# Seven gathered chunks shared by a group's four tiles, and a search and two rankings of VectorE moved

## The chip, the cores and the metric

The kernel runs on one NeuronCore of one Trainium2 chip. The metric is the device time of one execution in microseconds. The engines are TensorE (PE in the profile), VectorE (DVE), ScalarE (ACT), GpSimd (POOL) and the queue of SyncE (SP).

## What is computed

One graph-attention layer behind a layer norm, for 4096 nodes of 256 features and a 0/1 adjacency matrix of 4096 x 4096 (int32, 64 MB) in which about four entries of a row are set:

```python
h = jnp.maximum(_layernorm(x, axis=-1), 0.0)
neib_att = jnp.tanh(neigh @ Wn1 + bn1) @ Wn2 + bn2
value = neigh @ Wv + bv
x_att = jnp.tanh(h @ Wx1 + bx1) @ Wx2 + bx2
ws = jnp.einsum('nh,mh->nm', x_att, neib_att)
ws = jax.nn.leaky_relu(ws, negative_slope=0.01)
ws = jnp.where(adj > 0, ws, jnp.float32(NEG_BIG))
ws = jax.nn.softmax(ws, axis=1)
out = x + jnp.concatenate([h @ Wfx + bfx, ws @ value], axis=1)
```

## The kernel before, in words

The adjacency is so sparse that the kernel never makes the 4096 x 4096 scores. It makes a table in HBM with a row of `value` (128 numbers) and hidden features (32 numbers) for each neighbour, finds for each node the neighbours that are set, and gathers their table rows by indirect DMA. A dense path stands behind it for inputs that do not fit; it does not run here.

The 4096 rows are 8 groups of 4 tiles of 128 rows (G = 8, R = 4). For each tile ScalarE reads 2 MB of adjacency as bf16 (`read_adj`, L794) and TensorE packs the column numbers of set entries (`search`, L590 and L592); VectorE takes the largest 8 of each quarter (`cells`, L972), ranks them (`rank`, L985 to L997) and turns them into indices (`decode`, L1009 to L1029). A node's first J = 3 neighbours are its own gathers: 4 x 3 = 12 indirect DMAs for a group, one table row for each of 128 nodes (L460). Neighbours from the fourth on ("extra") are packed together: a running sum over the nodes (`place_extra`, L603) gives each node its first slot, and `extra_places` (L1035 to L1045) writes 0/1 matrices `pick` that say which node owns which slot. In the kernel before, each tile has CH = 2 chunks of 128 slots of its own, so a group has E = 8 chunks and 8 more indirect DMAs (`others`, L469).

Four sets of small f32 matmuls carry data between nodes and slots, one matmul for each chunk: `pick_extra` (L613, to psPick), `spread_scores` (L623, to psSpread), `give_back` (L631, to psBack) and `mix` (L641, to psMix). The profile counts two instructions for each. ScalarE makes the transposed matrices `pickT` in `extra_rows` (L854, L856).

All engines run hand-written orders over i = -1 .. 7. Pass i finishes group i (scores, softmax, sum) and searches group f = i + 2. I call such a pass a loop, and its top the first instruction of `extra_places` on VectorE (L1035). VectorE's order in a loop: extra_places(i+1), cells, own_scores(i), extra_index(i+1), softmax_in(i), cells, softmax_out(i), own_sum(i), shifts, rank and decode of the first two tiles, left_half, cells, weigh_extra(i), moments, cells, result(i), rank, keep_q, decode of the last two tiles. `shifts` (L952) feeds ScalarE's `normalise` (L822); on ScalarE a `read_adj` and then `tanh_hid` (L829) stand behind that. TensorE's order at a loop's end: `mix`, `turn_tx` (L570, waits for tanh_hid), `make_q`, `search`, `turn_x`, and then `place_extra` of the next loop, for which VectorE's next top waits.

TensorE also runs `warm_up` and `keep_warm` matmuls whose results nobody reads. GpSimd gathers group after group, each half of a group's own gathers when its `decode` is done (L1028) and the shared ones when `xindex` (L1062) is. The stores of all groups stand on SP behind the last adjacency load.

## Time and profile before

| | |
|---|---|
| median of 3 runs | 308.13 us (307.49 to 308.25) |
| the profiled execution: its time, its span | 308.61 us, 306.9 us |
| busy share PE / DVE / ACT / POOL | 81 / 70 / 59 / 63 % |
| mean granted clock of TensorE | 0.844 of full |
| chain that ended last | DVE 35%, PE 29%, DMA 11%, ACT 9%, POOL 7% |

The time is 1.7 us longer than the span, which runs from the first to the last instruction. Busy shares are averages over stages. The chain that ended last follows each step back to what released it.

### The profile page before, as it was taken

The numbers are of one execution on the slowest core, as the hardware profiler recorded it, in microseconds if no ns is written. First come the engines' busy times: TensorE is split into PE (matmuls) and PEld (weight loads), VectorE is DVE, ScalarE is ACT, GpSimd is POOL, SyncE is SP. The second block draws the span as 40 slices with busy tenths as digits, with TensorE's granted clock in tenths as the row PEclk, the third lists the DMA queues.
The fourth block names the chain that finished last, engine by engine and source line by source line (L and its number), as shares of the span: only waits on it lengthen the run. The fifth ranks groups of instructions, "written<-read, shape, count | busy, mean of one in ns | idle before, by whom it ended". The sixth has DMA issues, their size and how long they took to land.

```text
span 306.9 us, 4386 instructions
## 1 busy us (share of the span) xinstructions
PE 247.9 (81%) x1274; PEld 167.6 (55%) x1274; DVE 215.4 (70%) x991; ACT 181.1 (59%) x217; POOL 193.5 (63%) x204
## 2 busy tenths in 40 slices
PE   3997667699488969896999988978997897697493
PEld 3994343274136645564655756654674665365272
DVE  3354551874828797869857998889797979866253
ACT  1117657839968775877559859869885970050000
POOL 6365153377756768675675688777778777778300
PEclk9999789758959695969576999699789959979869
DMA  7999999999999998988888899799989931412202
GB/s 281 414 381 405 354 428 395 436 399 407 399 412 414 397 382 338 336 359 316 313 325 307 292 339 383 288 372 363 413 318 324 379 134 41 125 49 48 89 1 77
DMA packets 17437, 93.86 MB, mean 306 GB/s; under 512 B 4480, under 2 KB 6942, under 8 KB 13312
## 3 DMA queue, kind: packets, MB, share of 16 engines
q1 hardware_dynamic: 7632, 77.84, 64.3%
q0 software_dynamic: 7712, 10.69, 11.0%
q10 hardware_dynamic: 2064, 4.99, 4.3%
q8 instruction: 12, 0.20, 0.3%
q14 instruction: 17, 0.14, 0.1%
HBM read 89.12 MB, written 6.82 MB: 313 GB/s over the span
## 4 chain that ended last, share of the span: by engine, by line
DVE 35%; PE 29%; DMA 11%; ACT 9%; POOL 7%; issue 5%; SPq 1%; POOLq 0%; DVEq 0%; ACTq 0%
DMA adjt<-adj 8%; PE psS L592 8%; ACT bitsall L794 7%; PE psO L623 7%; DVE xall L1121 6%; DVE cand L972 5%; PE psO L641 5%; POOL colsall L460 4%; POOL colsall L469 3%; DVE pick L1045 3%; PE psT L537 3%; DVE colsall L1132 2%; DMA table<-bitsall 2%; DVE passed L1041 2%; PE psT L574 1%
## 5 line engine op out<-in xcount | busy, mean ns | idle before, releaser
L460 POOL DMA_INDIRECT colsall<-table,index x96 | 103.4, 1077 | 54.0 <-DVE index L1028 27.3
L794 ACT ACTIVATE bitsall<-adjt 128x4096 bf16<-128x4096 int32 x32 | 115.4, 3607 | 6.3 <-DMA adjt<-adj 6.3
L469 POOL DMA_INDIRECT colsall<-table,xindex x64 | 65.6, 1024 | 24.2 <-issue 17.9
L592 PE MATMUL psS<-bitsall,bitdiag 128*128 128x512 bf16 x256 | 79.3, 466 | 0.0
L592 PEld LDWEIGHTS psS<-bitsall,bitdiag 128*128 128x128 bf16 x256 | 26.2, 113 | 42.9 <-issue 28.4
L972 DVE MAX8 cand<-psS 128x8 f32<-128x128 f32 x128 | 28.2, 281 | 21.7 <-PE psS L592 21.7
L1121 DVE SCALAR_TENSOR_TENSOR xall<-colsall,pnorm,xall 128x128 f32<-128x128 f32 x96 | 26.1, 345 | 0.3
L564 PEld LDWEIGHTS psW<-wide_all,rowsT 128*128 128x128 f32 x128 | 21.1, 215 | 1.9 <-issue 1.3
L564 PE MATMUL psW<-wide_all,rowsT 128*128 128x160 f32 x128 | 22.1, 323 | 0.0
L590 PE MATMUL psS<-colcode,ones 1*128 1x512 f16 x32 | 14.7, 459 | 8.9 <-ACT bitsall L794 8.9
L613 PE MATMUL psE<-pk,pick 128*128 128x47 f32 x128 | 17.4, 305 | 5.5 <-DVE pick L1045 5.5
L613 PEld LDWEIGHTS psE<-pk,pick 128*128 128x128 f32 x128 | 16.7, 209 | 9.3 <-DVE pick L1045 8.9
L822 ACT ACTIVATE hgrp<-xall,shift,rstd 128x256 f32<-128x256 f32 x32 | 16.6, 587 | 4.5 <-DVE shift L952 4.5
L623 PE MATMUL psO<-spread,taball 128*128 128x13 f32 x64 | 12.6, 340 | 6.7 <-DVE spread L1083 6.7
L836 ACT ACTIVATE txT<-psT 128x128 f32<-128x128 f32 x8 | 2.2, 278 | 26.2 <-PE psT L570 26.2
L804 ACT ACTIVATE rowsT<-psT 128x1024 f32<-128x1024 f32 x8 | 8.2, 1025 | 14.8 <-PE psT L537 14.8
L860 ACT ACTIVATE prob<-leak 128x64 f32<-128x64 f32 x8 | 2.0, 254 | 24.9 <-DVE leak L1100 24.9
L623 PEld LDWEIGHTS psO<-spread,taball 128*128 128x128 f32 x64 | 12.2, 292 | 7.5 <-DVE spread L1083 7.5
L631 PEld LDWEIGHTS psO<-pnorm,pick 128*128 128x128 f32 x128 | 15.3, 193 | 1.5 <-DVE pnorm L1109 1.1
L547 PE MATMUL psW<-wide_all,colsall 128*128 128x160 f32 x64 | 11.6, 345 | 5.2 <-DMA colsall<-neighT 5.2
L641 PE MATMUL psO<-colsall,pickT 128*128 128x128 f32 x64 | 8.9, 297 | 7.8 <-DVE colsall L1132 7.8
L659 PE MATMUL psS<-bitsall,bitdiag 128*128 128x512 bf16 x53 | 15.2, 439 | 0.0
(152 smaller groups left out, 426.4 us busy)
## 6 DMA issues: line engine op xcount, KB each, us to landing
adjt<-adj SPq DMA_DIRECT2D x32, 2048.0 KB, 9.6
xall<-x SPq DMA_DIRECT2D x8, 512.0 KB, 13.3
out<-xall SPq DMA_DIRECT2D x8, 512.0 KB, 10.9
colsall<-neighT ACTq DMA_DIRECT2D x4, 512.0 KB, 7.8
colsall<-neighT SPq DMA_DIRECT2D x4, 512.0 KB, 9.2
colsall<-table,index POOLq DMA_INDIRECT x96
colsall<-table,xindex POOLq DMA_INDIRECT x64
table<-bitsall ACTq DMA_DIRECT2D x3, 320.0 KB, 11.8
```

The source lines that it names most:

```text
L460: nc.gpsimd.indirect_dma_start(cols[b][:, r, j, :], None, table[:, :], bass.IndirectOffsetOnAxis(ap=index[g % 2][:, r, j:j + 1], axis=0), ...
L469: nc.gpsimd.indirect_dma_start(cols[b][:, e // CH, J + e % CH, :], None, table[:, :], bass.IndirectOffsetOnAxis(ap=xindex[:, e:e + 1], axi ...
L564: last = nc.tensor.matmul(psW[:, o:o + TW], rowsT[g % 2][:, k, r * P:(r + 1) * P], wide_w["x"][:, k, :], start=False, stop=r % 2 == 1 and ...
L592: last = nc.tensor.matmul(psS[b][:], bitdiag[:, k, :], bits[c][:, k * CELL:(k + 1) * CELL], start=False, stop=k == NK - 1)
L613: last = nc.tensor.matmul(psPick[:, e, :], pick[g % 2][:, r, c * P:(c + 1) * P], pk[:, R * g + r, 0:PKW], start=True, stop=True)
L623: last = nc.tensor.matmul(psSpread[:, e // CH, :], pickT[g % 2][:, e, :], spread[:, e, :], start=e % CH == 0, stop=e % CH == CH - 1)
L631: last = nc.tensor.matmul(psBack[:, e, :], pick[g % 2][:, r, c * P:(c + 1) * P], pnorm[:, r, J:RANKS], start=True, stop=True)
L641: last = nc.tensor.matmul(psMix[:, r, :], pickT[g % 2][:, e, :], cols[b][:, r, J + c, 0:DO], start=c == 0, stop=c == CH - 1)
L794: nc.scalar.activation(bits[t % NB], adjt[t % NA][:], ACT.Relu, accum_out=adjsum[:, t:t + 1]).then_inc(adj_read, 1)
L822: nc.scalar.activation(hgrp[:, r, :], xall[:, t, :], ACT.Relu, scale=rstd[:, t:t + 1], bias=shift[:, t:t + 1]).then_inc(h_ready, 1)
L972: nc.vector.max(cand[:, r, 8 * s:8 * s + 8], psS[t % 2][:, s * w:(s + 1) * w]).then_inc(cells_kept, 1)
L1121: nc.vector.scalar_tensor_tensor(xr, cols[b][:, r, j, 0:DO], pnorm[:, r, j:j + 1], xr, ALU.mult, ALU.add).then_inc(own_added, 1)
```

## The change

The slots of the four tiles of a group now lie in one row of 7 x 128 = 896 slots. Tile r has the window of W = 224 slots from 224 r on. These windows do not end on a chunk's border: tiles 0 and 3 touch 2 chunks, tiles 1 and 2 touch 3, so there are 10 pairs of a tile and a chunk (`PAIRS`). A chunk that two tiles share is summed over both in PSUM. A group has 7 shared indirect DMAs in place of 8, and each of the four sets of matmuls has 10 in place of 8; `extra_rows` has 10 Square steps and a Relu over 1280 in place of 1024 elements. On VectorE every operation on slots is 7/8 as wide, and `extra_places` has one small addition more.

```diff
@@ -35,8 +35,19 @@
     RANKS = 16
     J = 3
     X = RANKS - J
-    CH = 2
-    E = R * CH
+    E = 7
+    W = E * P // R
+    CHUNKS = [(W * r // P, (W * (r + 1) - 1) // P + 1) for r in range(R)]
+    OF = [[r for r in range(R) if CHUNKS[r][0] <= c < CHUNKS[r][1]] for c in range(E)]
+    PAIRS = [(r, c) for c in range(E) for r in OF[c]]
+    NP = len(PAIRS)
+
+    WIN = [0]
+    for r in range(1, R):
+        WIN.append(WIN[-1] + W + max(P * CHUNKS[r - 1][1] - W * r, W * r - P * CHUNKS[r][0]))
+    LP = WIN[-1] + W
+    GAPS = [(WIN[r] + W, WIN[r + 1]) for r in range(R - 1)]
+    PICK = [[WIN[r] - W * r + P * c for c in range(E)] for r in range(R)]
...
                     for e in range(E):
                         if g == G - 1 and e == E - 2:
                             pool.sem_inc(last_rows, 1)
-                        nc.gpsimd.indirect_dma_start(cols[b][:, e // CH, J + e % CH, :], None, table[:, :],
+                        nc.gpsimd.indirect_dma_start(chunk[b][:, e, :], None, table[:, :],
                                                      bass.IndirectOffsetOnAxis(ap=xindex[:, e:e + 1], axis=0),
                                                      bounds_check=bound, oob_is_err=False).then_inc(xgathered[b], 16)
...
+            count_up(colno[:], W, 0)
+            count_up(rowno[:], 2 * P, 1)
             count_up(colid[:], 1, 0, 1)
-            nc.gpsimd.iota(negslot[:], pattern=[[P, CH], [-1, X]], base=0, channel_multiplier=0,
+            count_up(tileplace[:], R, 0, 0, W)
+            for p0, p1 in GAPS:
+                nc.gpsimd.memset(pickall[:, :, p0:p1], 0.0).then_inc(consts_ready, 1)
+            nc.gpsimd.iota(negslot[:], pattern=[[P, E], [-1, X]], base=0, channel_multiplier=0,
...
                     pe.wait_ge(result_ready, g)
-                for e in range(E):
-                    last = nc.tensor.matmul(psSpread[:, e // CH, :], pickT[g % 2][:, e, :], spread[:, e, :],
-                                            start=e % CH == 0, stop=e % CH == CH - 1)
+                for r in range(R):
+                    c0, c1 = CHUNKS[r]
+                    for c in range(c0, c1):
+                        last = nc.tensor.matmul(psSpread[:, r, :], pickT[g % 2][:, PAIRS.index((r, c)), :], spread[:, c, :],
+                                                start=c == c0, stop=c == c1 - 1)
                 last.then_inc(spread_made, 1)
...
-                                            start=True, stop=True)
+                for r, c in PAIRS:
+                    o = PICK[r][c]
+                    last = nc.tensor.matmul(psBack[:, c, :], pick[g % 2][:, o:o + P], pnorm[:, r, J:RANKS],
+                                            start=r == OF[c][0], stop=r == OF[c][-1])
...
@@ -850,9 +873,10 @@
                     for j in (6, 7):
                         act.wait_ge(table_stored[j], 16)
 
-                for e in range(E):
-                    nc.scalar.activation(pickT[b][:, e, :], rowno[:], ACT.Square, bias=got[b][:, e, PKR:PKR + 1]).then_inc(away_from, 1)
-                act.wait_ge(away_from, E * (g + 1))
+                for n, (r, c) in enumerate(PAIRS):
+                    nc.scalar.activation(pickT[b][:, n, :], rowno[:, P * (r % 2):P * (r % 2 + 1)], ACT.Square,
+                                         bias=got[b][:, c, PKR:PKR + 1]).then_inc(away_from, 1)
+                act.wait_ge(away_from, NP * (g + 1))
                 nc.scalar.activation(pickT[b], pickT[b], ACT.Relu, bias=1.0, scale=-1.0).then_inc(pickT_ready, 1)
...
@@ -1032,17 +1056,19 @@
             def extra_places(g):
                 b = g % 2
                 dve.wait_ge(start_made, g + 1)
-                nc.vector.tensor_copy(pk[:, tiles(g), PKS], psStart).then_inc(start_copied, 1)
-                nc.vector.tensor_tensor(ends[:, tiles(g)], psStart, extra[:], ALU.add).then_inc(ends_ready, 1)
-                dve.wait_ge(ends_ready, g + 1)
                 if g > 0:
                     dve.wait_ge(pick_ready, R * g)
+                nc.vector.tensor_copy(start[:], psStart).then_inc(start_copied, 1)
+                nc.vector.tensor_tensor(ends[:, tiles(g)], psStart, extra[:], ALU.add).then_inc(ends_ready, 1)
+                nc.vector.tensor_tensor(pk[:, tiles(g), PKS], psStart, tileplace[:], ALU.add).then_inc(start_copied, 1)
+                dve.wait_ge(ends_ready, g + 1)
                 for r in range(R):
                     nc.vector.tensor_scalar(passed[:, r, :], colno[:], ends[:, R * g + r:R * g + r + 1], None,
                                             ALU.is_ge).then_inc(passed_ready, 1)
+                dve.wait_ge(start_copied, 2 * (g + 1))
                 for r in range(R):
                     dve.wait_ge(passed_ready, R * g + r + 1)
-                    nc.vector.scalar_tensor_tensor(pick[b][:, r, :], colno[:], pk[:, R * g + r, PKS:PKS + 1], passed[:, r, :],
+                    nc.vector.scalar_tensor_tensor(pick[b][:, WIN[r]:WIN[r] + W], colno[:], start[:, r:r + 1], passed[:, r, :],
                                                    ALU.is_ge, ALU.subtract).then_inc(pick_ready, 1)
 
...
-                theirs = cols[b][:, :, J:J + CH, 0:DO]
-                nc.vector.tensor_tensor(theirs, theirs, xprob[:].rearrange("p (r c) -> p r c", c=CH).unsqueeze(3).to_broadcast([P, R, CH, DO]),
+                theirs = chunk[b][:, :, 0:DO]
+                nc.vector.tensor_tensor(theirs, theirs, xprob[:].unsqueeze(2).to_broadcast([P, E, DO]),
                                         ALU.mult).then_inc(xweighted, 1)
...
@@ -1211,20 +1233,21 @@
                     own_scores(i)
                 if exists(i + 1):
                     extra_index(i + 1)
+                if exists(f):
+                    cells(R * f + 1)
                 if exists(i):
                     softmax_in(i)
                 if exists(f):
-                    cells(R * f + 1)
+                    rank(f, 0)
                 if exists(i):
                     softmax_out(i)
+                if exists(f):
+                    decode(f, 0)
                 if exists(i):
                     own_sum(i, range(J if i < G - 1 else J - 1))
                 if exists(i + 3):
                     shifts(i + 3)
                 if exists(f):
-                    if len(PARTS[f]) > 1:
-                        rank(f, 0)
-                        decode(f, 0)
                     left_half(f)
                     cells(R * f + 2)
                 if exists(i):
@@ -1237,16 +1260,17 @@
                     moments(i + 5)
                 if exists(f):
                     cells(R * f + 3)
+                if exists(f):
+                    rank(f, len(PARTS[f]) - 1)
                 if exists(i):
                     result(i)
                 if exists(f):
-                    rank(f, len(PARTS[f]) - 1)
                     keep_q(f)
                     decode(f, len(PARTS[f]) - 1)
```

The matmuls of `pick_extra` and `mix` change as those of `give_back` and `spread_scores` do. Buffers are laid out anew for this (`pickall` with three short gaps of zeros, `chunk` behind the own rows in `colsall`), and `vsum` and `bias_rest` lie in `pickT0`.

What moves on VectorE is shown at three places, before and after: two of loop i = 3, one at the end of loop i = 2 (all loops from i = 0 to 5 are alike there). First the wait for `spread_scores`. Before, in program order (xindex is the last result of `extra_index`, the first score and what follows is `softmax_in`, the MAX into cand is `cells` of tile 4f + 1):

```order
L1062 TENSOR_SCALAR xindex<-xsum 128x8
L1091 TENSOR_TENSOR score<-psO,pk 128x4x13
L1094 SCALAR_TENSOR_TENSOR leak<-score 128x64
L1096 TENSOR_TENSOR leak<-leak,unmask 128x64
L1098 TENSOR_REDUCE smax<-leak 128x4
L1100 TENSOR_TENSOR leak<-leak,smax 128x64
L972 MAX cand<-psS 128x8 x4
L1105 TENSOR_REDUCE zsum<-prob 128x4
```

And in the changed kernel:

```order
L1086 TENSOR_SCALAR xindex<-xsum 128x7
L996 MAX cand<-psS 128x8 x4
L1113 TENSOR_TENSOR score<-psO,pk 128x4x13
L1116 SCALAR_TENSOR_TENSOR leak<-score 128x64
L1118 TENSOR_TENSOR leak<-leak,unmask 128x64
L1120 TENSOR_REDUCE smax<-leak 128x4
L1122 TENSOR_TENSOR leak<-leak,smax 128x64
L1009 TENSOR_SCALAR topbits<-cand 128x64
L1011 TENSOR_TENSOR cand<-cand,topbits 128x2x32
```

The `cells` now stand ahead of the score that waits for TensorE, and the first ranking (topbits and what follows, seven rows with ten instructions) stands where `cells` stood, while ScalarE takes the exponential.

Second, the place of `shifts`, whose shift is what ScalarE's `normalise` waits for. Before (pnorm ends `softmax_out`, xall with x12 is `own_sum`, topbits begins the first ranking):

```order
L1109 TENSOR_TENSOR pnorm<-prob,zinv 128x64
L1121 SCALAR_TENSOR_TENSOR xall<-colsall,pnorm,xall 128x128 x12
L952 SCALAR_TENSOR_TENSOR shift<-meanvar,rstd 128x4
L985 TENSOR_SCALAR topbits<-cand 128x64
L987 TENSOR_TENSOR cand<-cand,topbits 128x2x32
L985 TENSOR_SCALAR topbits<-cand 128x64
```

And in the changed kernel (the rows from place to pk end the first `decode`, xall<-psW is `left_half`):

```order
L1047 SCALAR_TENSOR_TENSOR place<-codeband,coden 128x32
L1049 TENSOR_SCALAR extra<-count 128x2
L1052 TENSOR_TENSOR index<-place,away 128x32
L1053 TENSOR_SCALAR pk<-place 128x2x13
L1143 SCALAR_TENSOR_TENSOR xall<-colsall,pnorm,xall 128x128 x12
L976 SCALAR_TENSOR_TENSOR shift<-meanvar,rstd 128x4
L983 TENSOR_TENSOR xall<-psW,xall 128x4x128
```

The first ranking and decode stood behind the shift and now stand ahead of `own_sum` and of the shift.

Third, the end of the loop, where the sum of TensorE's `mix` is added (xall<-psO, in `result`). Before (cand is `cells` of tile 4f + 3, topbits to code the second ranking, pk<-psT is `keep_q`):

```order
L972 MAX cand<-psS 128x8 x4
L1139 TENSOR_TENSOR xall<-psO,xall 128x4x128
L985 TENSOR_SCALAR topbits<-cand 128x64
L987 TENSOR_TENSOR cand<-cand,topbits 128x2x32
L985 TENSOR_SCALAR topbits<-cand 128x64
L987 TENSOR_TENSOR cand<-cand,topbits 128x2x32
L991 MAX code<-cand 128x8 x2
L994 MATCH_REPLACE cand<-code,cand 128x96 x2
L997 MAX code<-cand 128x8 x2
L963 COPY pk<-psT 128x4x33
L1009 TENSOR_SCALAR codebits<-code 128x32
```

And in the changed kernel:

```order
L996 MAX cand<-psS 128x8 x4
L1009 TENSOR_SCALAR topbits<-cand 128x64
L1011 TENSOR_TENSOR cand<-cand,topbits 128x2x32
L1009 TENSOR_SCALAR topbits<-cand 128x64
L1011 TENSOR_TENSOR cand<-cand,topbits 128x2x32
L1015 MAX code<-cand 128x8 x2
L1018 MATCH_REPLACE cand<-code,cand 128x96 x2
L1021 MAX code<-cand 128x8 x2
L1161 TENSOR_TENSOR xall<-psO,xall 128x4x128
L987 COPY pk<-psT 128x4x33
L1033 TENSOR_SCALAR codebits<-code 128x32
```

The second ranking now stands ahead of the result; `keep_q` follows the result at once.

## Rows read from the trace of the kernel before

**Rows 1.** The page's costliest groups, columns as in its heading: GpSimd's two gathers.
```profile
L460 POOL DMA_INDIRECT colsall<-table,index x96 | 103.4, 1077 | 54.0 <-DVE index L1028 27.3
...
L469 POOL DMA_INDIRECT colsall<-table,xindex x64 | 65.6, 1024 | 24.2 <-issue 17.9
```
**Rows 2.** Timeline of GpSimd: start us, us, instruction, idle before it in brackets.
```profile
175.02 0.99 POOL L460 DMA_INDIRECT colsall<-table,index  x1 [1.43 <-DVE index L1028]
...
285.81 1.00 POOL L469 DMA_INDIRECT colsall<-table,xindex  x1 [0.30 <-issue]
```
**Rows 3.** What VectorE waited for: us in total, times, longest us.
```profile
DVE score L1091 <- PE psO L623: 15.0, 8, 3.6
...
DVE xall L1139 <- PE psO L641: 8.3, 7, 2.1
```
**Rows 4.** Timeline of all engines, the loop from 211.39 to 238.88 us.
```profile
211.39 0.17 DVE L1035 COPY pk<-psE 128x4 f32<-128x4 f32 x1 [0.21 <-PE psE L603]
...
216.71 2.44 ACT L854 ACTIVATE taball<-rowno,got 128x128 f32<-128x128 f16 x8
...
216.86 2.58 PE L623 MATMUL psO<-spread,pickT 128*128 128x13 f32 x16 [0.70 <-DVE spread L1083]
...
219.48 0.21 DVE L1091 TENSOR_TENSOR score<-psO,pk 128x52 f32<-128x52 f32 x1 [1.51 <-PE psO L623]
...
220.64 0.88 DVE L972 MAX8 cand<-psS 128x8 f32<-128x128 f32 x4
...
225.33 0.15 DVE L952 SCALAR_TENSOR_TENSOR shift<-meanvar,rstd 128x4 f32<-128x4 f32 x1
...
229.09 0.69 DVE L959 TENSOR_TENSOR xall<-psW,xall 128x512 f32<-128x512 f32 x1
...
231.10 0.26 ACT L829 ACTIVATE tx<-psW 128x128 f32<-128x128 f32 x1
...
232.34 2.05 PE L641 MATMUL psO<-colsall,pickT 128*128 128x128 f32 x16 [1.85 <-DVE colsall L1132]
...
234.23 0.27 PE L570 MATMUL psT<-ident,tx 128*128 128x128 f32 x1
...
238.88 0.17 DVE L1035 COPY pk<-psE 128x4 f32<-128x4 f32 x1 [0.21 <-PE psE L603]
```
**Rows 5.** Groups of VectorE by form: busy us, mean ns of one, idle before.
```profile
L1045 DVE SCALAR_TENSOR_TENSOR pick<-colno,pk,passed 128x256 f32<-128x256 f16 x32 | 13.3, 475 | 0.0
```
**Rows 6.** Timeline of TensorE in the loops at 58, 93 and 124 us.
```profile
62.74 3.49 PE L613 MATMUL psE<-pk,pick 128*128 128x47 f32 x16
...
114.46 2.78 PE L641 MATMUL psO<-colsall,pickT 128*128 128x128 f32 x16 [2.60 <-DVE colsall L1132]
...
145.56 3.14 PE L641 MATMUL psO<-colsall,taball 128*128 128x128 f32 x16 [2.66 <-DVE colsall L1132]
```
**Rows 7.** Timeline of VectorE where the loops of 92.79, 123.93 and 156.66 us begin.
```profile
92.79 0.17 DVE L1035 COPY pk<-psE 128x4 f32<-128x4 f32 x1 [3.46 <-PE psE L603]
...
123.93 0.17 DVE L1035 COPY pk<-psE 128x4 f32<-128x4 f32 x1 [2.49 <-PE psE L603]
...
156.66 0.17 DVE L1035 COPY pk<-psE 128x4 f32<-128x4 f32 x1 [3.76 <-PE psE L603]
```
**Rows 8.** A stretch of 1 us: length, PE busy, granted clock, DMA share, GB/s.
```profile
147.00:148.00 1.00, 1.00 (x6) 0.50 1.13 475
```
**Rows 9.** Timeline of all engines from the last group on.
```profile
265.68 0.19 DVE L1028 TENSOR_TENSOR index<-place,away 128x32 uint32<-128x32 f32 x1
...
266.00 0.17 DVE L1035 COPY pk<-psE 128x4 f32<-128x4 f32 x1
...
288.42 0.42 DVE L1075 TENSOR_TENSOR prodx<-colsall,got 128x256 f32<-128x256 f32 x1 [3.88 <-DMA colsall<-table,xindex]
...
289.98 3.59 PE L623 MATMUL psO<-spread,taball 128*128 128x13 f32 x16 [4.56 <-DVE spread L1083]
...
302.50 0.69 DVE L1139 TENSOR_TENSOR xall<-psO,xall 128x512 f32<-128x512 f32 x1 [1.04 <-PE psO L641]
```

More of the change, by code:

```diff
@@ L353, in preln_gnn @@
         pe_gate, dve_gate = sem("pe_gate"), sem("dve_gate")
-        NPC = 11
+        NPC = 12 + len(GAPS)
         def tiles(g):
@@ L628, in give_back @@
                 pe.wait_ge(pnorm_ready, g + 1)
-                for e in range(E):
-                    r, c = e // CH, e % CH
-                    last = nc.tensor.matmul(psBack[:, e, :], pick[g % 2][:, r, c * P:(c + 1) * P], pnorm[:, r, J:RANKS],
-                                            start=True, stop=True)
+                for r, c in PAIRS:
+                    o = PICK[r][c]
+                    last = nc.tensor.matmul(psBack[:, c, :], pick[g % 2][:, o:o + P], pnorm[:, r, J:RANKS],
+                                            start=r == OF[c][0], stop=r == OF[c][-1])
                 last.then_inc(back_made, 1)
@@ L638, in mix @@
                 pe.wait_ge(backx_ready, g + 1)
-                for e in range(E):
-                    r, c = e // CH, e % CH
-                    last = nc.tensor.matmul(psMix[:, r, :], pickT[g % 2][:, e, :], cols[b][:, r, J + c, 0:DO],
-                                            start=c == 0, stop=c == CH - 1)
+                for r in range(R):
+                    c0, c1 = CHUNKS[r]
+                    for c in range(c0, c1):
+                        last = nc.tensor.matmul(psMix[:, r, :], pickT[g % 2][:, PAIRS.index((r, c)), :], chunk[b][:, c, 0:DO],
+                                                start=c == c0, stop=c == c1 - 1)
                 last.then_inc(mixed, 1)
```

54 lines of the change are left out of this document (26 added, 28 removed).

## Prediction

> **What bounds the kernel now.** I read first which engine waits for whom. VectorE's two large waits of every loop are for TensorE: at the score behind `spread_scores` and at the result behind `mix`, 15.0 and 8.3 us in all [rows 3]. The timeline of one late loop shows how the two engines hand work to each other [rows 4]: VectorE waits 1.51 us for spread (until 219.48), TensorE then 1.85 us for VectorE's weighted rows (until 232.34), and from the start of `mix` to the next top the chain is TensorE's: 238.88 - 232.34 = 6.54 us. The loop lasts 238.88 - 211.39 = 27.49 us.
>
> GpSimd looks idle for a third of the span, but the timeline of its queue says otherwise for the second half: its last real wait ends at 175.02 and its last gather starts at 285.81 [rows 2]. In between stand the 80 gathers of groups 4 to 7, (285.81 + 1.00 - 175.02) / 80 = 1.40 us each, two small power operations included. The issuing itself takes 1.0 to 1.1 us [rows 1]. So at the end two things are nearly tied: GpSimd's queue, and the loops of VectorE and TensorE. Of group 7, the last index is written at 265.68 and the top comes at 266.00; from there the last 6 own and the 8 shared gathers run to 286.8 and land by 288.42 [rows 2, 9].
>
> The early loops are longer: tops at 92.79, 123.93, 156.66 [rows 7], so 31.14 and 32.73 us. In both, TensorE stood 2.60 and 2.66 us before `mix`, and `mix` took 2.78 and 3.14 us [rows 6] against 2.05 in the late loop [rows 4]. A stretch inside shows the granted clock at 0.50, the level of 1.2 GHz [rows 8]. From `mix` to the next top these two loops take 123.93 - 114.46 = 9.47 and 156.66 - 145.56 = 11.10 us, not 6.54. There the clock fell behind the stand before `mix`; with the stand of 1.85 us it did not.
>
> **The change, part by part.** I give times from a loop's top.
>
> *GpSimd* loses one gather of 20 in each group: 1.40 us each. If it alone set the end, groups 4 to 7 would give 5.6 us.
>
> *TensorE* gets 2 matmuls (4 instructions) more in each of four sets. `mix` shows 2.05/16 = 0.13 us for an instruction at full clock, 3.14/16 = 0.20 at the slow one [rows 4, 6]. So each set grows by 0.5 to 0.8 us, whether it streams 128 columns or 13: spread took 2.58 us for 16 of 13 columns [rows 4]. The Trainium skill (TensorE: Matmul & The Clock Gate, Back-to-back issue gap) gives a matmul of 1 to 64 columns some 60 cycles; by that the 12 added instructions of the three narrow sets would cost only some 0.3 us a loop. The rows show about five times that, because each matmul here also loads 128 columns of f32 weights, and I take the rows.
>
> *ScalarE* gets 2 Square steps more, 2.44/8 = 0.31 us each [rows 4], and a wider Relu; I take 0.9 us a loop (bounds 0.6 and 1.2). In the late loops this lies before the exponential, which now has the first ranking to hide behind. Without that cover it would cost up to 0.9 us.
>
> *VectorE* works on 7/8 of the width: `pick` took 4 x 0.475 us [rows 5], so 0.2 us less at most; with the other slot operations and one small addition more I take 0.3 us a loop less (bounds 0 and 0.5).
>
> *The moved search and rankings.* In the late loop the spread starts at about +5.3 and ends not at +8.1 (219.48) but at +8.6. `cells` (0.8 us, at 220.64 [rows 4]) now lies inside this wait and is no longer behind it. The first ranking and decode, 229.09 - 225.4 = 3.7 us [rows 4], move ahead of own_sum, left_half and weigh_extra. The sum to the start of `mix` holds the same work: 20.95 + 0.5 - 0.8 - 0.2 = +20.45. The second ranking (about 2.4 us of VectorE) fills the wait for `mix`; what is queued behind it, the result, is wanted by nobody soon.
>
> But `shifts` now stands behind ranking and decode: 13.94 + 0.5 - 0.8 + 3.7 = +17.3 in place of +13.94 [rows 4]. Queued behind it on ScalarE are `normalise`, a `read_adj` and `tanh_hid`: from shift to tanh 231.10 - 225.33 = 5.77 us. The tanh was done at +20.0 with some 2.9 us to spare before `turn_tx` (234.23, +22.84). Now it starts at +23.1, and `turn_tx` at +23.4, while `mix` would be done at +22.9. From `turn_tx` to the top is 238.88 - 234.23 = 4.65 us. So a late loop takes 28.0 us: **0.5 to 0.6 longer than now**, although VectorE's waits are filled. Where a stall goes: from VectorE's score and result to TensorE's wait for tanh. If spread runs wholly at full clock (+7.8), the loop takes 27.2.
>
> The loops, one by one:
> - i = -1: the 20 instructions of pick at the slow clock, 3.49/16 x 4 = 0.87 us [rows 6], then ScalarE's 0.9, both on the chain that goes on through `read_adj`: **+1.7**.
> - i = 0 and 1: the same work as in the late loop, and TensorE's stand before `mix` shrinks. Its own work up to there grows by 1.5 us or more, and VectorE comes 0.5 us earlier and no longer late by a slow spread followed by `cells`. I get 1.2 to 1.3 us for the stand, less than the 1.85 after which the clock held. Then each takes some 28.0 to 28.7 us, I take 28.5: -2.6 and -4.2, **-6.8**.
> - i = 2, 3, 4: tops 156.66 to 238.88, 82.22 us in three loops [rows 4, 7]; with 28.0 each **+1.8**.
> - i = 5: no `read_adj` and no normalise stand in ScalarE's way. VectorE's chain: `mix` at +20.45, then cells 0.8, ranking 2.4, result, keep_q and decode some 2.0, place 0.25: 25.9 against 266.00 - 238.88 = 27.12: **-1.2**.
> - i = 6: from the top to the last group's prodx now 288.42 - 266.00 = 22.42 us, which waits 3.88 us for the gathers [rows 9]. One gather less and the index 0.4 us earlier give 20.6 at most; VectorE itself, whose waits for got, spread, exponential, give-back and mix all grow, comes at +20.2. **-2.2** (bounds -1.4 and -2.6).
> - the end: from prodx to the last result four things grow: spread 3.59/16 x 4 = 0.9 [rows 9], give-back 0.45, mix 0.5, less 0.15 on VectorE: **+1.7**.
>
> Sum: 1.7 - 6.8 + 1.8 - 1.2 - 2.2 + 1.7 = -5.0. The profiled execution took 308.61 us, 0.5 over the median of 308.13. 308.6 - 5.0 = 303.6 in its terms, 303.1 against the median. The early gain is the least sure; I say **303.5**.
>
> **The rivals.**
> *The clock still falls behind `mix` in the early loops.* Then they give nothing, and each longer `mix` costs 0.8 more: -6.8 becomes about +1.5, the sum +3.3, the time 311.5 us, slower. For it: the added matmuls are short and load weights more than they stream, and the waits at `turn_tx` are new. Against it: the stand itself is shorter than any after which it fell. It decides where the two loops together give less than 1.8 us. If one of the two falls, the time is about 307.5. A fall that is new in a late loop costs 3 to 4.5 us, by the 9.47 and 11.10 against 6.54. I give both early ones 0.15, one early or one or two new late falls 0.22.
>
> *GpSimd's queue is what counts.* Then the end moves with 4 x 1.40 us, less the 1.7 of the end: 308.6 - 3.9 = 304.7. Against it: after the change GpSimd needs 19 x 1.40 = 26.6 us a group and the loops 28, so it waits again. Chance 0.10, and its time lies by my own.
>
> *ScalarE is not late.* Spread is at full clock or the wait at tanh is covered: 27.2 in the late loops and 27.5 in the early ones, -4.4 more: 299 to 300. Chance 0.15.
>
> *The change does not do what it says:* VectorE's waits at score and result stay as they are, since TensorE's sets are longer and the stall moves. Then only GpSimd's gather and the end count: 308 to 309. Chance 0.08.
>
> My own case keeps 0.30, with its own range 301 to 306.
>
> **How the numbers follow.** A change under 0.3% can't be told from none here. Faster come: my case 0.30, GpSimd's 0.10, ScalarE's 0.15, and about half of the one-fall cases, 0.11: 0.66. Within 0.3%: 0.04 of the one-fall cases and most of the last, 0.06: 0.10. Slower: 0.15 + 0.07 and a rest of 0.02: 0.24. The range goes from 299.5 (ScalarE on time) to 310.5, which leaves out most of the case in which the clock falls twice.
>
> **What would show it in the profile after.** Each step has its row: `cells` and the ranking ahead of pnorm with the wait at the score near 1 us; the wait at the result gone; `got` waited for by VectorE, some 0.4 us, as new; TensorE's `turn_tx` waiting for ScalarE's tanh about 0.5 us in loops 2 to 4, and ScalarE no longer waiting at txT 3 us but hardly at all; the stand before `mix` near 1.2 us, and a granted clock of 1.00 from `mix` to the top in all loops; tops 28 us apart; GpSimd waiting for indices again after 175 us; the last gathers ending near 280. I am wrong if the clock is at 0.50 behind `mix`, if ScalarE has the tanh done before `mix` ends (then the shift is not late), or if the first loop's +1.7 is taken up by something else there.

## The result and the profile after

The changed kernel takes 297.79 us (297.13 to 300.37, 4 runs) against 307.82 us (307.49 to 308.25, 4 runs) beside it: ratio 0.972, interval 0.9665 to 0.9775. It is faster by 10 us, where I had said 4.6, and the time lies below my range. Its profiled execution took 297.89 us. Executions of one kernel differ by several per cent here, so a ratio leaves out, on both sides, those more than 1.5% above the fastest of their kernel; the profile of the kernel before, of 308.61 us, is of such a slow execution.

The page of the changed kernel, its chain and two of its costliest groups (columns as in [rows 1]):

```profile
PE 35%; DVE 26%; ACT 17%; DMA 16%; issue 4%; SPq 1%; DVEq 0%; ACTq 0%
...
L485 POOL DMA_INDIRECT colsall<-table,xindex x56 | 58.5, 1045 | 20.5 <-issue 16.0
```

GpSimd has 8 gathers less. In the chain, TensorE now has the first place, where VectorE had it before with the same 35%. ScalarE and the DMA have 33% together, where they had 20%: the adjacency loads and `read_adj` now matter more. The waits of the changed kernel:

```profile
ACT hgrp L845 <- DVE shift L976: 15.9, 5, 3.5
...
DVE score L1113 <- PE psO L645: 11.0, 8, 2.4
...
DVE xall L1161 <- PE psO L664: 5.4, 2, 3.9
...
DVE slot L1079 <- ACT got L865: 3.0, 7, 1.1
```

And the last two of these waits as they were before:

```profile
ACT hgrp L822 <- DVE shift L952: 4.5, 5, 0.9
...
DVE slot L1053 <- ACT got L842: 0.6, 1, 0.6
```

Against [rows 3] the score's wait has shrunk from 15.0 to 11.0 us and the result's from 8.3 to 5.4, all that is left of it in the last two loops. The wait of ScalarE's `normalise` for the shift and VectorE's for ScalarE's `got` have grown.

The timeline of the changed kernel, the loop from 118.65 us (before: the loop from 123.93 us in [rows 7]):

```profile
118.65 0.16 DVE L1061 COPY start<-psE 128x4 f32<-128x4 f32 x1 [0.72 <-PE psE L623]
...
123.88 3.47 PE L645 MATMUL psO<-spread,taball 128*128 128x13 f32 x20 [0.18 <-DVE spread L1105]
...
127.38 0.21 DVE L1113 TENSOR_TENSOR score<-psO,pk 128x52 f32<-128x52 f32 x1 [1.28 <-PE psO L645]
...
135.73 0.18 DVE L976 SCALAR_TENSOR_TENSOR shift<-meanvar,rstd 128x4 f32<-128x4 f32 x1
...
135.94 2.07 ACT L845 ACTIVATE hgrp<-xall,shift,rstd 128x256 f32<-128x256 f32 x4 [3.41 <-DVE shift L976]
...
138.92 2.50 PE L664 MATMUL psO<-colsall,taball 128*128 128x128 f32 x20 [0.53 <-DVE colsall L1154]
...
141.83 0.33 PE L590 MATMUL psT<-ident,tx 128*128 128x128 f32 x1 [0.41 <-ACT tx L852]
```

`mix` starts 20.3 us behind the top after a stand of 0.53 us, and takes 2.50/20 = 0.125 us an instruction. The shift comes at +17.1, and TensorE's `turn_tx` waits 0.41 us for the tanh behind it and starts at +23.2. The prediction had +20.45, +17.3 and +23.4. From `mix` to the next top (the windows view: length, busy of PE, PEld, DVE, ACT, POOL, granted clock, DMA share, GB/s) the first two loops show, after the change:

```profile
111.04:118.65 7.61, 6.83 (x44) 4.92 (x44) 6.68 (x38) 6.76 (x7) 6.28 (x7) 1.00 0.89 340
138.92:146.53 7.61, 6.83 (x44) 4.92 (x44) 6.69 (x39) 6.77 (x7) 4.34 (x5) 1.00 0.81 297
```

and before it:

```profile
114.46:123.93 9.47, 9.10 (x40) 5.79 (x40) 6.44 (x38) 3.90 (x4) 7.75 (x8) 0.64 0.90 334
145.56:156.66 11.10, 10.73 (x40) 7.04 (x40) 6.44 (x39) 3.91 (x4) 7.78 (x8) 0.54 0.86 315
```

TensorE has more instructions there now and needs less time: the clock holds at 1.00. GpSimd after the change, from 175 us on:

```profile
228.97 0.99 POOL L476 DMA_INDIRECT colsall<-table,index  x1 [1.50 <-DVE index L1052]
...
255.74 1.00 POOL L476 DMA_INDIRECT colsall<-table,index  x1 [1.23 <-DVE index L1052]
...
272.11 1.48 POOL L485 DMA_INDIRECT colsall<-table,xindex  x1 [0.31 <-issue]
```

It waits for indices again, and its last gather starts at 272.11 us, 13.7 earlier than in [rows 2]. The end of the changed kernel, all engines:

```profile
278.25 0.39 DVE L1099 TENSOR_TENSOR prodx<-colsall,got 128x224 f32<-128x224 f32 x1
...
279.74 2.41 PE L645 MATMUL psO<-spread,taball 128*128 128x13 f32 x20 [0.52 <-DVE spread L1105]
...
291.98 0.69 DVE L1161 TENSOR_TENSOR xall<-psO,xall 128x512 f32<-128x512 f32 x1 [1.49 <-PE psO L664]
```

Unlike in [rows 9] the last prodx waits for no transfer, and the last spread runs at full clock. By parts, from the tops of VectorE in both profiles (us):

| part | before | after | difference | predicted |
|---|---|---|---|---|
| up to the first top | 58.07 | 57.83 | -0.2 | 0 |
| i = -1 | 34.72 | 33.03 | -1.7 | +1.7 |
| i = 0 and 1 | 31.14, 32.73 | 27.79, 27.88 | -8.2 | -6.8 |
| i = 2, 3, 4 | 82.22 in all | 28.47, 26.64, 28.71 | +1.6 | +1.8 |
| i = 5 | 27.12 | 25.25 | -1.9 | -1.2 |
| i = 6, top to prodx | 22.42 | 22.65 | +0.2 | -2.2 |
| prodx to last result | 14.77 | 14.42 | -0.35 | +1.7 |
| sum | | | -10.5 | -5.0 |

### The profile page after: what moved, and what is told of

The parts are those of the page before. It is cut to its first block, busy times and chain, and to the rows that moved or that the text cites. A ratio compares the mean times of both kernels' runs of the same rounds, so it can differ in the third digit from the quotient of the medians.

```text
span 296.2 us, 4670 instructions
## 1 busy us (share of the span) xinstructions
PE 253.8 (86%) x1402; PEld 178.5 (60%) x1402; DVE 216.3 (73%) x999; ACT 187.2 (63%) x233; POOL 187.3 (63%) x200
## 4 chain that ended last, share of the span: by engine, by line
PE 35%; DVE 26%; ACT 17%; DMA 16%; issue 4%; SPq 1%; DVEq 0%; ACTq 0%
DMA adjt<-adj 14%; ACT bitsall L817 14%; PE psO L645 9%; PE psS L612 8%; DVE xall L1143 5%; PE psS L682 3%; DVE pickall L1071 3%; PE psO L653 3%; PE psO L664 3%; ACT hgrp L845 3%; PE psT L557 2%; DMA table<-bitsall 2%; DVE passed L1066 2%; DVE cand L996 2%; PE psS L610 1%
## 5 line engine op out<-in xcount | busy, mean ns | idle before, releaser
L612 PE MATMUL psS<-bitsall,bitdiag 128*128 128x512 bf16 x256 | 76.5, 453 | 0.0
L485 POOL DMA_INDIRECT colsall<-table,xindex x56 | 58.5, 1045 | 20.5 <-issue 16.0
L633 PEld LDWEIGHTS psE<-pk,pickall 128*128 128x128 f32 x160 | 18.5, 192 | 8.5 <-DVE pickall L1071 8.5
L633 PE MATMUL psE<-pk,pickall 128*128 128x47 f32 x160 | 19.4, 289 | 4.5 <-DVE pickall L1071 4.4
L610 PE MATMUL psS<-colcode,ones 1*128 1x512 f16 x32 | 13.8, 433 | 10.7 <-ACT bitsall L817 10.7
L653 PEld LDWEIGHTS psO<-pnorm,pickall 128*128 128x128 f32 x160 | 21.0, 210 | 0.8 <-DVE pnorm L1131 0.4
L653 PE MATMUL psO<-pnorm,pickall 128*128 128x13 f32 x160 | 20.4, 269 | 0.0
L682 PE MATMUL psS<-bitsall,bitdiag 128*128 128x512 bf16 x53 | 16.7, 472 | 0.0
L645 PE MATMUL psO<-spread,pickT 128*128 128x13 f32 x80 | 15.0, 333 | 0.5 <-DVE spread L1105 0.5
L645 PEld LDWEIGHTS psO<-spread,pickT 128*128 128x128 f32 x80 | 14.7, 284 | 0.9 <-DVE spread L1105 0.9
L567 PEld LDWEIGHTS psW<-wide_all,colsall 128*128 128x128 f32 x64 | 10.7, 222 | 5.3 <-DMA wide_all<-wide 5.3
L827 ACT ACTIVATE rowsT<-psT 128x1024 f32<-128x1024 f32 x8 | 8.2, 1024 | 8.8 <-PE psT L557 8.8
```

What stands on the lines that cost most here:

```text
L485: nc.gpsimd.indirect_dma_start(chunk[b][:, e, :], None, table[:, :], bass.IndirectOffsetOnAxis(ap=xindex[:, e:e + 1], axis=0), bounds_chec ...
L612: last = nc.tensor.matmul(psS[b][:], bitdiag[:, k, :], bits[c][:, k * CELL:(k + 1) * CELL], start=False, stop=k == NK - 1)
L633: last = nc.tensor.matmul(psPick[:, c, :], pick[g % 2][:, o:o + P], pk[:, R * g + r, 0:PKW], start=r == OF[c][0], stop=r == OF[c][-1])
L645: last = nc.tensor.matmul(psSpread[:, r, :], pickT[g % 2][:, PAIRS.index((r, c)), :], spread[:, c, :], start=c == c0, stop=c == c1 - 1)
L653: last = nc.tensor.matmul(psBack[:, c, :], pick[g % 2][:, o:o + P], pnorm[:, r, J:RANKS], start=r == OF[c][0], stop=r == OF[c][-1])
L682: nc.tensor.matmul(psS[0][:], bitdiag[:, k % NK, :], bits[(NT - 1) % NB][:, 0:CELL], start=True, stop=True)
```

## The experiments

The kernel before was run beside each group of experiments and spreads: 305.7 (298.07 to 310.28, 7 runs), 306.69 (301.12 to 310.08 and one of 408.72, 17 runs), 306.72 (302.39 to 310.10, 19 runs) and 308.54 us (301.39 to 311.09, 7 runs). Its mean clock goes with the time: 0.873 in the execution of 298.07 us, 0.821 in that of 310.28. Its four runs beside the result all lay above the median of three of these groups. The four groups below ran on four different chips, so across them only the kernel before on the same chip makes times comparable. I call the time that TensorE stands idle ahead of `mix` the stand, and a drop of the granted clock behind it a fall. In the kernel before, `mix` to the top takes 6.5 us when the clock holds.

### First group: the parts apart

**order_only**: the kernel before with the new order of VectorE (the hunks of the change from line 1211 on) and 8 chunks.

```diff
+                if exists(f):
+                    cells(R * f + 1)
                 if exists(i):
                     softmax_in(i)
                 if exists(f):
-                    cells(R * f + 1)
+                    rank(f, 0)
                 if exists(i):
                     softmax_out(i)
+                if exists(f):
+                    decode(f, 0)
...
+                if exists(f):
+                    rank(f, len(PARTS[f]) - 1)
                 if exists(i):
                     result(i)
```

> The kernel before with only VectorE's new order (8 chunks, 8 pairs). Theory A (the gain is TensorE's clock: the stand before mix in loops 0 and 1 gets short enough for the clock to hold): the stand shrinks from 2.6 to about 1.5 us, loops 0 and 1 take about 28 us, time 299 to 303 us. Theory B (the gain is one gather less, beside filled waits of VectorE): GpSimd's queue still needs 20 gathers a group and ends the loops as before; time 305 to 308 us.

Measured: 302.30 us (301.76 to 303.12, 4 runs). The stands shrank to 0.34 to 1.89 us, but from `mix` to the top three of six loops took 9.10 to 9.14 us at a granted clock of 0.81. The first of them, in TensorE's and ScalarE's timeline:

```profile
110.90 2.05 PE L641 MATMUL psO<-colsall,pickT 128*128 128x128 f32 x16 [0.36 <-DVE colsall L1132]
113.35 0.25 ACT L829 ACTIVATE tx<-psW 128x128 f32<-128x128 f32 x1
113.65 0.33 PE L570 MATMUL psT<-ident,tx 128*128 128x128 f32 x1 [0.70 <-ACT tx L829]
...
115.67 3.38 PE L592 MATMUL psS<-bitsall,bitdiag 128*128 128x512 bf16 x8
```

The stand is 0.36 us, the wait for the tanh 0.70, and the search behind it runs 3.38 us for what takes 1.90 at full clock. The order alone comes 3.4 us below the median beside it, inside the spread of the kernel before. A short stand doesn't by itself hold the clock, and the two waits behind `mix` don't explain the fall either: they are as long (0.70 and 0.37 us) in the loops with stands of 1.09 and 1.51 us, where the clock held.

**chunks_only**: the changed kernel with VectorE's old order (the same hunks taken back).

```diff
                 if exists(i):
                     softmax_in(i)
                 if exists(f):
-                    rank(f, 0)
+                    cells(R * f + 1)
```

> The changed kernel with VectorE's old order (7 chunks, 10 pairs). Theory A: TensorE's own work before mix grows by 1.5 us, so the stand shrinks to about 1.5 us, but spread is later by 0.5; the clock may hold, 301 to 305 us, or fall as before, 309 to 311 us. Theory B: 5.6 us of gathers less and 1.7 us more at the end, 304 us, with early loops as long as before.

Measured: 308.86 us (304.34 to 313.97, 4 runs). The chunks alone give nothing, and the time spreads over 9.6 us. In the profile of 304.34 us stands of 0.73 to 1.85 us held (6.97 to 6.98 us to the top), one of 2.30 us was followed by a fall (8.69 us at 0.61).

**hold_start**: the kernel before, TensorE kept busy longer ahead of the first `place_extra` (it then stands 0.89 us there, not 2.62).

```diff
             search(3)
-            warm_up(8)
+            warm_up(16)
             place_extra(0)
```

> The kernel before with 8 more idle matmuls (512 columns) in the 2.62 us in which TensorE stands before the first place_extra. Theory A: the granted clock stays at 1.00 from 57.8 us on, the loop of 58 us loses 1.5 to 3 us, time 305 to 307 us. Theory B: the clock there doesn't matter, adjacency loads or ScalarE set that loop: 308 us.

Measured: 306.91 us (305.07 to 308.61), no gain. `pick` ran at full clock (16 instructions in 1.98 us) and the first loop still took 34.24 us. Between 70 and 80 us the granted clock was 0.66, behind a stand of 4.37 us in which TensorE waited for `read_adj`. Later the clock fell three times behind `mix`, in loops 1, 2 and 5, where the profile of 308.61 us had falls in loops 0 and 1:

```profile
140.50 2.74 PE L641 MATMUL psO<-colsall,taball 128*128 128x128 f32 x16 [2.49 <-DVE colsall L1132]
```

**hold_mix**: the kernel before, with 7 wide matmuls that nobody reads ahead of `mix` in loops 0 and 1.

```diff
+            def hold(t, n):
+                pe.wait_ge(cells_kept, SEG * (t + 1))
+                for k in range(n):
+                    nc.tensor.matmul(psS[0][:], identb[:], bitdiag[:, 0:4, :].rearrange("p k w -> p (k w)"), start=True, stop=True)
...
+                if i in (0, 1):
+                    hold(R * f + 2, 7)
                 if exists(i):
                     mix(i)
```

> The kernel before with 7 idle matmuls (512 columns) in the stand before mix in loops 0 and 1 only. Theory A: the clock stays at 1.00 from mix to the next top, both loops take 27.5 us in place of 31.1 and 32.7: 8 to 9 us less, 299 to 301 us. Theory B: nothing changes but up to 0.5 us later mixes: 308 us.

Measured: 304.28 us (303.75 to 304.92). The two loops did what was expected: `mix` to the top in 6.60 and 6.63 us at 1.00, and they took 55.4 us in place of 63.9. The total didn't: against the profile before, the last prodx came 8.0 us earlier (2.8 of it by the first loop), the clock fell in loop 4 (7.92 us at 0.78), and from prodx to the last result it took 18.12 us, not 14.77. VectorE, last group:

```profile
280.41 0.43 DVE L1082 TENSOR_TENSOR prodx<-colsall,got 128x256 f32<-128x256 f32 x1 [5.08 <-DMA colsall<-table,xindex]
```

VectorE waited 5.08 us for the last rows, more than in any other profile, and TensorE then stood 5.77 us before the last spread and ran it at the slow clock (3.59 us). So part of what the early loops had saved seems to have been lost again behind the gathers. That pointed to the saved gather, which I had given no part in the early gain.

### Second group: repeats, the shift and the gather

**after_again** and **before_again**: both kernels once more, unedited.

> The changed kernel once more, beside the kernel before. The kernel before took from 298 to 310 us in its last seven executions, with mean granted clocks from 0.821 to 0.873. Theory A (the stand before mix decides whether the clock falls, and before the change it is a toss): the changed kernel stays near 298 us in nearly all executions, and its mean clock at 0.87; the kernel before spreads again. Theory B (the changed kernel was lucky): it spreads as widely, 294 to 306 us.

> The kernel before, for another profile. Theory A: every loop from mix to the next top takes either 6.5 us at a clock of 1.00 or 9 to 11 us with a fall, and the sum of the falls explains its time within 1 us. Theory B: the spread of its times has another place, for instance the adjacency loads.

Measured: 297.92 us (296.32 to 302.82, 8 runs), ratio 0.975 (0.9683 to 0.9817), and 305.99 us (303.50 to 311.76, 10 runs). After: 1.00 behind `mix` in all six loops again. Before: of six stands 1.96, 1.73, 2.07 and 2.37 us held, 2.71 and 2.72 were followed by falls (9.48 us at 0.64, 8.24 at 0.59), this time in loops 4 and 5 (from `mix` to the top: length, TensorE busy, granted clock, DMA share, GB/s):

```profile
223.17:232.65 9.48, 9.11 (x40) 0.64 0.98 339
254.23:262.47 8.24, 7.87 (x31) 0.59 0.34 106
```

The falls of the kernel before are not tied to loops 0 and 1; they wander. This execution took 304.31 us. Its loops 0 and 1 took 54.7 us, less than the 55.7 of the changed kernel; what the change takes from it are loops 4 and 5, 60.9 against 54.0 us. The falls cost some 7.4 us in the one profile of the kernel before and 4.8 in the other, while the spans differ by 4.4 (306.9 and 302.5), so they don't explain its time within the 1 us expected.

**shift_early**: the changed kernel with `shifts` back ahead of the ranking.

```diff
                 if exists(i):
                     softmax_in(i)
+                if exists(i + 3):
+                    shifts(i + 3)
                 if exists(f):
                     rank(f, 0)
...
-                if exists(i + 3):
-                    shifts(i + 3)
                 if exists(f):
                     left_half(f)
```

> The changed kernel with shifts right behind softmax_in, ahead of the first ranking. If ScalarE's late tanh is a cost (my step): ScalarE is done with tanh before mix ends, from mix to the next top 7.0 us in place of 7.6, five loops, time 2.5 to 3.5 us less than the changed kernel. Rival: TensorE's end of the loop is not what the next top waits for, or the clock falls more often; same time or slower.

Measured: 296.16 us (294.60 to 297.20, 6 runs), ratio to the kernel before 0.9701 (0.9637 to 0.9764), 1.8 us below the changed kernel beside it, though the ranges touch. From `mix` to the top 6.93 to 7.25 us in the first five loops, not 7.61. The late shift costs 0.4 to 0.7 us a loop, as the prediction had it, though the total fell by less than the 2.5 to 3.5 us expected. GpSimd waits for an index only 0.3 us in all from 175 us on: the next limit is near. This is the fastest version that does all the work.

**gather_6**: the changed kernel without the seventh shared gather, so that its output lacks those table rows.

```diff
-                    for e in range(E):
+                    for e in range(E - 1):
...
-                dve.wait_ge(xgathered[b], 16 * E * (g // NCB + 1))
+                dve.wait_ge(xgathered[b], 16 * (E - 1) * (g // NCB + 1))
```

> The changed kernel without the seventh shared gather of each group (the table rows of those slots are left out of scores and sum). If GpSimd's queue sets the end, each gather is worth 1.4 us from 175 us on, so 4 to 6 us less. My reading (GpSimd waits again after the change): 0 to 1 us less.

Measured: 300.59 us (296.60 to 302.04). One gather less still gives nothing: GpSimd waits 6.7 us for the indices of its own gathers from 175 us on. The changed kernel's 19 gathers don't bind in its loops either: it waits for indices too. But this profile, of 299.77 us, is also the only one with the new order and 10 pairs in which the clock fell behind a `mix`, in loop 0, after a stand of 1.34 us:

```profile
111.79:121.08 9.29, 8.51 (x44) 0.82 0.88 331
```

So a small gain of the gather could hide behind this fall, and the changed order does not rule falls out.

### Third group: hold the clock everywhere, with 20 gathers

**hold_all**: as hold_mix, with 6 matmuls in each of loops 0 to 5. **order_hold**: the same with the new order of VectorE.

```diff
+                if i in range(6):
+                    hold(R * f + 2, 6)
                 if exists(i):
                     mix(i)
```

> The kernel before with 6 idle matmuls (512 columns) ahead of mix in loops 0 to 5, nothing else. If falls of the clock behind mix are what the kernel before loses: every loop takes 6.5 to 7 us from mix to the next top at a clock of 1.00, loops of 27 to 28 us, time 298 to 301 us and no longer spread over 10 us. Rival: the falls follow from something else (the narrow matmuls ahead), clock and spread stay, 304 to 308 us.

> VectorE's new order with 8 chunks, and the same idle matmuls ahead of mix in loops 0 to 5. order_only fell in three of its loops (9.1 us in place of 7.45). If the chunks help only by keeping TensorE busy ahead of mix: 297 to 299 us, like the changed kernel. If the seventh and eighth gather or the narrower VectorE work count: still 301 to 303 us.

Measured: 303.87 us (299.66 to 306.49, 10 runs), ratio 0.9961 (0.9899 to 1.0023), and 303.93 us (300.80 to 305.50, 10 runs), ratio 0.9956 (0.9901 to 1.0011). In hold_all's profile, its fastest execution, every `mix` reaches the top in 6.35 to 6.63 us at 1.00; here is loop 0:

```profile
112.29 2.05 PE L641 MATMUL psO<-colsall,pickT 128*128 128x128 f32 x16 [0.25 <-DVE colsall L1139]
```

VectorE's last prodx waits 0.80 us for the last rows there. The mean clock doesn't explain hold_all's longer executions: it was 0.865 in that of 299.66 us and 0.869 in that of 306.49. In order_hold's profile of 302.67 us the clock fell once more, in loop 2 (9.06 us at 0.81, after a stand of 0.19), GpSimd waits for indices 0.6 us in all from 175 us on, and the gathers are last. GpSimd and VectorE:

```profile
277.67 1.00 POOL L469 DMA_INDIRECT colsall<-table,xindex  x1 [0.30 <-issue]
280.25 0.43 DVE L1082 TENSOR_TENSOR prodx<-colsall,got 128x256 f32<-128x256 f32 x1 [3.75 <-DMA colsall<-table,xindex]
```

So with 20 gathers the medians stay at 303.9 us, with the added matmuls alone and with them and the new order.

**shift_start**: shift_early with 16 in place of 8 warm_up matmuls, as in hold_start.

> shift_early with 8 more idle matmuls in the stand ahead of the first place_extra. If the clock falls at 57 us in some executions and costs the first loop 2 to 3 us (36.8 us in shift_early's profile against 33.0 in the changed kernel's): 294 to 295.5 us. Rival: that loop is set by adjacency loads and ScalarE: same as shift_early, 296 us.

Measured: 296.69 us (295.74 to 297.08), ratio 0.9719 (0.9637 to 0.9801). No difference from shift_early that can be seen, and the first loop took 34.37 us.

**rank2_back**: the changed kernel with the second ranking behind the result again.

```diff
-                if exists(f):
-                    rank(f, len(PARTS[f]) - 1)
                 if exists(i):
                     result(i)
                 if exists(f):
+                    rank(f, len(PARTS[f]) - 1)
                     keep_q(f)
```

> The changed kernel with the second ranking back behind the result. If filling VectorE's wait for mix is a gain of its own: VectorE comes 2 us later to decode and to the top, loops 1 us longer, 303 to 305 us. Mine: from mix to the top TensorE's chain of 7.6 us sets the end, VectorE has slack of 0.7 to 1.5 us, so about 1 us a loop is lost: 300 to 303 us. If it is hidden wholly: 298 us.

Measured: 299.51 us (298.37 to 305.74), ratio 0.9817 (0.9701 to 0.9932); four loops of 27.3 us, no fall behind `mix`. It lies 1.6 us above after_again's median, within the ranges of both, so the move of the second ranking shows no gain clear of the spread. The moves of the first ranking and of the search were not taken apart.

### Fourth group: the same, with 19 gathers

**order_hold_19** and **hold_all_19**: order_hold and hold_all without the eighth shared gather of each group, and so without its table rows.

```diff
-                    for e in range(E):
+                    for e in range(E - 1):
```

> order_hold without the eighth shared gather of each group (the table rows of those slots are left out of scores and sum). If GpSimd's 20 gathers a group bind it (VectorE waits 3.8 us for the last rows, GpSimd hardly waits after 175 us): that wait goes, GpSimd waits for indices again, 298 to 301 us. If not: 304 us, as order_hold.

> hold_all, VectorE's old order, without the eighth shared gather of each group (left out as in order_hold_19). Same two readings: 300 to 302 us if the gathers bind it, 304 us if not. What then is left to the changed kernel's 298 us is the worth of the new order.

Measured: 297.38 us (294.68 to 298.31), ratio 0.9841 (0.9731 to 0.9951), and 295.93 us (294.95 to 296.38), ratio 0.9766 (0.9649 to 0.9882). From the medians with 20 gathers that is 6.5 and 7.9 us less, though the kernel before was slower on this chip (308.54 against 306.72 us); no execution of either pair with 19 gathers was as slow as any with 20. By the ratios the gather is worth 1.2 and 2.0%. The expected sign did not show: GpSimd waits for an index only 1.0 and 0.9 us in all from 175 us on, so with loops near 27 us its queue is busy nearly all the time with 19 gathers too. The same two rows of order_hold_19:

```profile
272.27 1.00 POOL L469 DMA_INDIRECT colsall<-table,xindex  x1 [0.31 <-issue]
275.68 0.43 DVE L1082 TENSOR_TENSOR prodx<-colsall,got 128x256 f32<-128x256 f32 x1 [2.07 <-DMA colsall<-table,xindex]
```

Top to prodx takes 21.52 us, with 20 gathers 24.99. Behind prodx the two profiles differ as much again, by the clock (windows of TensorE alone: length, busy, granted clock), first with 20 gathers, then with 19:

```profile
280.25:297.28 17.03, 14.50 (x62) 0.60 0.01 2
```

```profile
275.68:289.01 13.33, 10.43 (x63) 0.87 0.00 1
```

There spread stood 4.46 us and ran 3.59, or stood 2.76 and ran 1.96. A late gather costs its own time and, in this pair, a clock that fell in the stand. In the pair hold_all and hold_all_19 it doesn't: 15.73 and 15.96 us, both partly at the slow clock. The profiles of that pair, 299.66 and 296.26 us, differ by only 3.4 us, 1.3 of it in the first loop and 0.8 in the wait for the last rows; where the rest of the 7.9 us between the medians lies no profile shows.

## Why the prediction was right in sign and short in size

**Right.** The early loops' gain against the profile before is the clock behind `mix`, as I had it. The stands fell to 0.33 and 0.53 us, the clock held, and 8.2 us came where I had 6.8. The repeat and hold_mix show the same: 6.5 to 6.6 us or 7.6 with the clock held, 9.5 to 11.1 without. The late shift is there: 7.61 us from `mix` to the top, 28.0 - 20.45 = 7.55 by my working, and shift_early takes half a microsecond of it back. The three late loops together came within 0.2 us, but by luck: one by one they took 28.47, 26.64 and 28.71 us where I had 28.0 for each. Loop 5 came within 0.7. The added instructions cost what the rows said, 2.50 against 2.05 us for `mix`.

The falls behind `mix` in the profiles without added matmuls there, loops 0 to 5: with the old order and 8 chunks (before, before_again, hold_start) 7 of 18; with 7 chunks alone 1 of 6; with the new order alone 3 of 6, milder ones, at 0.81; with both (after, after_again, shift_early, shift_start, rank2_back) none of 30, and 1 of 6 in gather_6. By these few profiles it takes both parts to keep the clock; why the added chunk matmuls help the new order is not shown.

**Wrong, first: "i = -1: +1.7".** I priced the four added instructions of `pick` at the slow clock of [rows 6], as if that clock belonged to the place. After the change the clock there was full. TensorE, after and before:

```profile
57.62 0.18 PE L623 MATMUL psE<-extra,before 128*128 128x4 bf16 x1 [2.62 <-DVE extra L1049]
...
60.45 2.43 PE L633 MATMUL psE<-pk,pickall 128*128 128x47 f32 x20
```

```profile
57.84 0.19 PE L603 MATMUL psE<-extra,before 128*128 128x4 bf16 x1 [2.62 <-DVE extra L1025]
```

The stand is 2.62 us in both; in one execution the clock fell behind it, in the other it didn't, and 20 instructions then took 2.43 us where 16 had taken 3.49. The change doesn't touch the stretch up to there. So the term had +0.87 us for `pick` and got -1.06, and the loop -1.7, 3.4 us from the forecast. That is a matter of the execution: the repeat of the changed kernel took 34.34 us for this loop, 0.4 less than before, and the sixteen profiles show 31.5 to 36.8 us. hold_start and shift_start, which fill that stand, gain nothing in the total and show first loops of 34.2 and 34.4 us, and in before_again the clock fell there and the loop took 33.41. So the cause of that loop's length is not settled.

**Wrong, second: the end's +1.7.** The same step: the last spread was priced at 3.59/16, the slow clock of [rows 9]. It had stood 4.56 us because the gathers were late. With the gathers early it stood 0.52 us and ran at full clock, 2.41 us for 20, and the end came to -0.35 us. Over all sixteen profiles prodx to the last result took 13.3 to 18.6 us, 18.6 in after_again, so this part too goes by the execution.

**Wrong, third: loop 6, -2.2.** It came to +0.2, with no wait for a transfer left. TensorE's sets ran at the slow clock there: spread 3.48, give_back 4.28, `mix` 3.25 us, and VectorE waited 3.95 us for the last of them. I had let VectorE come at +20.2 with all sets at full clock.

**Wrong, fourth: the rivals kept apart what belongs together.** I wrote of GpSimd that "after the change GpSimd needs 19 x 1.40 = 26.6 us a group and the loops 28, so it waits again". That is so, and is shown by its waits. What I left out is the other side: with 20 gathers it needs 28.0 us a group, as much as the loops with a held clock. This put no wrong term into the sum, which took the loops' gain as if nothing else bound them; it made the gather look like a rival of the clock. The medians show that they work together: with the added matmuls and 20 gathers 303.9 us, with 19 295.9 and 297.4; 19 gathers with the changed matmuls in the old order 308.9; the new order with 20 gathers 302.3. Against the kernel before on the same chip each part alone gives at most 3.4 us (the chunks alone lose 3.2), both together 8.8 to 12.6. One case is missing, the kernel before with 19 gathers and nothing else: chunks_only has the longer sets of matmuls too, so how much a gather less is worth while the clock wanders is argued, not shown.

**The size.** My base, the profile of 308.61 us, was one with two long falls. The kernel before has executions from 298 to 312 us. Part of the 10 us of the result is where the first four runs of before happened to lie: in the two largest groups beside the experiments its median is 306.7, not 307.8, and against that the repeat of the changed kernel gives 306.69 - 297.92 = 8.8 us. The two terms of +1.7 came to -1.7 and -0.35 us in the profile of the result and to -0.4 and +3.8 in that of the repeat: no single number was right for them. The last gather, which the prediction had ending near 280 us, was issued by 273.6; 3.4 us of that are the first loop's.

**Open.** Why chunks_only spreads over 304 to 314 us, and whether hold_all's other executions, at 300.6 to 306.5 us, lose their time in the loops or in the tail: only its fastest was profiled. With the eighth gather its transfer is left out too; no run leaves GpSimd's instruction in and takes only the transfer away.

## What to carry to other kernels

When two engines are nearly tied, price the parts of a change together: here the matmuls that hold the clock saved hardly anything with 20 gathers on the queue (303.87 against 306.72 us), and with 19 the same matmuls came to 295.93, against 308.54. A clock seen in one execution is not a property of the place; before it goes into a sum, look at a second profile, and at whether the stand ahead of it is near the length at which both outcomes occur, and put the price as a range. Time handed to a queue shows as a wait for a transfer in the last group.

## What the runs showed of the hardware

- Behind a stand of TensorE the granted clock may fall or not. With VectorE's old order it held after stands of 0.3 to 2.4 us ahead of `mix` and fell after 2.3 to 2.9 (to 0.54 to 0.78 on the mean up to the top); at 2.62 us ahead of `place_extra` one execution shows a fall and another none.
- In order_only it fell after three short idle stretches in a row (0.36, 0.70 and 0.37 us), none of which is long, and held in the same kernel after 1.09, 0.70 and 0.37. I can't tell from these runs what in the history decides.
- A program on one core, the same each time, spread over 4% (298.07 to 310.28 us in one group of 7 runs), with mean clocks from 0.873 to 0.821.
- Spread's 20 matmul instructions of 13 columns, each with a load of 128 columns of weights, took 2.41 us at full clock, 0.12 us each. The Trainium skill (TensorE: Matmul & The Clock Gate, Back-to-back issue gap) gives an isolated matmul of 1 to 64 columns some 60 cycles, and says that in a stream of weight loads and matmuls both set the spacing. The trace agrees with the second; the first is too short for these sets.
- GpSimd's indirect gathers of 128 rows each followed each other at 1.37 to 1.45 us on the mean from 175 us on, waits included, in all sixteen profiles.
- The tail of the changed kernel, from the last prodx on, is the same arithmetic in each execution and lasted 14.4 and 18.6 us in two profiles of it.
